# Attention and expert block on one core: where the four products with the values of a head group stand in TensorE's order

## The chip, the cores and the metric

One Trainium2 chip, one of its cores. The metric is the device time of one execution in microseconds (us), the median of several runs.

## The reference

The input x is 8 batches of 512 tokens of 128 channels. The block computes x = x + layernorm(attention(layernorm(x))) and then x = x + layernorm(experts(layernorm(x))).

The attention has 16 heads of 8 channels. For each batch and head, scores = q k^T * scale, a mask by chunks of 64 tokens sets the scores of earlier chunks and of later tokens in the own chunk to minus infinity, then softmax over the keys, then the product with the values, then the output projection:

```
scores = jnp.einsum('bqhd,bkhd->bhqk', q, k) * attn_scale[0]
scores = jnp.where(mask[None, None], -jnp.inf, scores)
attn = jax.nn.softmax(scores, axis=-1)
out = jnp.einsum('bhqk,bkhd->bqhd', attn, v).reshape(B, T, C)
```

The second half is a router with 16 experts of inner width 64, two of them chosen for each token, and a shared expert.

## The kernel before

The kernel is written engine by engine, each with its instructions in an order written out by hand, and semaphores between them. It has two phases: attention for all eight batches (to about 437 us of the profile), then the experts. The change is in the first.

A batch is worked on in four head groups of four heads, called A, B, C and D here. `iteration(b, tail, stage)` of TensorE writes the order for the four groups of batch b. Beside the attention of batch b it also does the rest of batch b-1 (`tail`: output projection, second layernorm, router logits) and the preparation of batch b+1 (`stage`: transposes of its normalised x, the q, k and v projections). The first batch has no tail, the last one no stage. The batches 1 to 6 are one hardware loop.

For each group there are four kinds of work on TensorE:

- **Ahead units** (`scores`, line 437, and their mask product, line 440), six in a group, called ahead unit 0 to 5 by their place m. They compute scores of a later group with queries on the partitions, for VectorE to take each query's maximum over the keys (`maxima`, line 933). They write two PSUM buffers `ps_a` in turn, so a unit waits until the maxima of the unit two before it are done (`maxes_done`). The unit and number of heads change with m; unit 2 is the smallest (512 columns), units 0 and 5 have 768, the others 1024.
- **Shift transposes** (`shift_rows`, line 453): the maxima of the next group, split by GpSimd (`split_shift`, lines 1289 and 1292), are brought to rows, and ScalarE copies them beside the queries (`place_shift`, line 735), so that the next scores come out with the maximum subtracted.
- **T units** (`scores_T`, line 470), eleven in a group, T0 to T10: scores with keys on the partitions, in two PSUM banks `ps_b` in turn. ScalarE takes the exponential of each (line 747) and writes it to `pt`. A T unit waits for the exponential two before it. T0 to T3 are key tile 3 (512 columns), T4 to T7 key tile 2 (384 columns), T8 and T9 key tile 1, T10 key tile 0.
- **Value blocks** (`values`, line 486), four in a group, k = 3, 2, 1, 0: the products of the exponentials of the group before with its values, in `ps_o`. A block has four products of 32 weight columns, one for each head, that lie in four column parts of the array and run at the same time; each is two passes, so the profile counts eight. Block k has 128(k+1) columns. Their semaphore is `pv_done`.

```
def values(b, g, k):
    if k == NT - 1:
        pe.wait_ge(v_placed, n + 1)
...
            pe.wait_ge(o_evacuated, n)
...
    pe.wait_ge(masks_done, n * 6 + (3 if k >= 2 else 6))
```

GpSimd masks the exponentials (`mask_exponentials`, lines 1273 and 1278) in two steps, one for key tiles 2 and 3 (blocks 3 and 2), late in the own group, and one for key tiles 0 and 1 (blocks 1 and 0), at the start of the next. The exponentials that overwrite `pt` wait for the blocks of the group before: exponential 0 for block 3, 4 for block 2, 8 for block 1, 10 for block 0. After exponential 7 ScalarE copies `ps_o` out (`evacuate_o`, line 752, waits for block 0) and then places the next shift. GpSimd's `place_v` (line 1259) in group A waits for block 0 as well. SyncE's loads of a group's q and k operands wait for T10.

VectorE has the six maxima of a group in order, and between them the pieces of the tail and the stage: in group A the low part of the transposed x (`split_lo`, line 913) behind maxima 0 and the statistics of the batch after next (`norm_stats`, lines 890 and 894) behind maxima 1; in group C the row added to the projection (`add_bo`, line 948) behind maxima 0, its statistics behind maxima 1, a normalisation (line 900) behind maxima 2 and another behind maxima 3, which waits for GpSimd's inverse deviation (`inverse_deviation`, lines 1247 and 1250).

Of the kernel before, what the change touches and what calls it, by code (L numbers as in the profile page):

```python
# [65 lines left out]
def exp_bank(v):  # L66

    return v % 2 if v < SHIFT_PLACE else (v + 1) % 2
# [16 lines left out]
def use_number(b, name):  # L85

    if b is None:
        return STAGE.index(name)
    after_prologue = len(STAGE)
    after_first = after_prologue + len(FIRST_USES)  # L90
    if isinstance(b, int) and b == 0:
        return after_prologue + FIRST_USES.index(name)
    if isinstance(b, int) and b == B - 1:
        return after_first + len(USES) * (B - 2) + LAST_USES.index(name)
    if isinstance(b, int) and b == B:
        return after_first + len(USES) * (B - 2) + len(LAST_USES) + TAIL.index(name)
    return b * len(USES) + (after_first - len(USES) + USES.index(name))
# [8 lines left out]
def follower(b, g, stage):  # L106

    if g < G - 1:
        return b, g + 1
    return (b + 1, 0) if stage else None  # L110


def units_ahead(b, g, stage, m):


    steps, u = (1, m + NU // 2) if m < NU // 2 else (2, m - NU // 2)
    if g + steps < G:
        return b, g + steps, u
    return (b + 1, g + steps - G, u) if stage else None
# [20 lines left out]
def block_kernel(nc, x, w_attn, cols, w13, w2, b13, gate_w, rows, be2, const, out):  # L140
    ctx = ExitStack()
    with ctx:
# [243 lines left out]
        def _(pe):  # L386
# [14 lines left out]
            def transpose_tiles(number, src):  # L401
                claim_misc(number)
                for t in range(NT):
                    last = nc.tensor.transpose(ps_m[:, P * t:P * t + P], src[:, t, :], ident)
                last.then_inc(misc_ready, 1)
# [15 lines left out]
            def scores(b, g, u):  # L421

                t, heads = MAX_UNITS[u]
                n6 = b * (G * NU) + (g * NU + u)
                if not (isinstance(b, int) and b == 0 and g == 0 and u < 2):
                    pe.wait_ge(maxes_done, n6 - 1)
                if u == 0:
                    pe.wait_ge(kq_in[g], b * (16 * GROUP_DMAS) + 16 * GROUP_DMAS)
                width = T - P * t
                pitch = 512 if width > 256 else width  # L430
                a = ps_a[u % 2]
                per_bank = T // pitch
                heads_of = [heads[i:i + per_bank] for i in range(0, len(heads), per_bank)]
                banks = [a[:, T * i:T * i + len(js) * pitch].rearrange("p (j k) -> p j k", k=pitch)
                         for i, js in enumerate(heads_of)]
                for bank, js in zip(banks, heads_of):
                    nc.tensor.matmul(bank[:, :, 0:width], qd[0:ROWS, g, P * t:P * t + P],  # L437
                                     km[0:ROWS, g, js[0]:js[-1] + 1, P * t:T], start=True, stop=False)
                for bank, js in zip(banks, heads_of):
                    last = nc.tensor.matmul(bank[:, :, 0:P], ident_bf[:, :],  # L440
                                            mask_bf[:, :].unsqueeze(1).broadcast_to([P, len(js), P]),
                                            start=False, stop=True)
                last.then_inc(scores_ready, 1)
# [12 lines left out]
            def scores_T(b, g, v):  # L456

                k, heads = EXP_UNITS[v]
                n = b * G + g
                if v == 0:  # L460
                    pe.wait_ge(shift_placed, n + 1)
                if v == SHIFT_PLACE + 1 and not (isinstance(n, int) and n == B * G - 1):
                    pe.wait_ge(shift_placed, n + 2)
                elif not (isinstance(n, int) and n == 0 and v < 2):

                    pe.wait_ge(exps_done, n * NV + (v if v == SHIFT_PLACE else v - 1))
                width = P * (k + 1)
                bank = ps_b[exp_bank(v)]
                for i, j in enumerate(heads):
                    last = nc.tensor.matmul(bank[:, i * width:i * width + width],  # L470
                                            km[0:ROWS_SHIFTED, g, j, P * k:P * k + P],
                                            qd[0:ROWS_SHIFTED, g, 0:width], start=True, stop=True)
                last.then_inc(st_ready, 1)

            def values(b, g, k):

                n = b * G + g
                if k == NT - 1:
                    pe.wait_ge(v_placed, n + 1)
                    if not (isinstance(n, int) and n == 0):  # L480
                        pe.wait_ge(o_evacuated, n)

                pe.wait_ge(masks_done, n * 6 + (3 if k >= 2 else 6))
                width = P * (k + 1)
                for j in range(HG):
                    last = nc.tensor.matmul(ps_o[32 * j:32 * j + VW, 0:width], vaug[:, k, HG * g + j, :],  # L486
                                            pt[:, k, j, T - width:T], start=k == NT - 1, stop=k == 0)
                last.then_inc(pv_done, 1)
# [20 lines left out]
            def iteration(b, tail, stage):  # L509
                def use(name):  # L510
                    return use_number(b, name)

                for g in range(G):
                    ahead = [units_ahead(b, g, stage, m) for m in range(NU)]
                    before = (b, g - 1) if g else (b - 1, G - 1)
                    has_before = tail or g > 0

                    def scores_ahead(m):
                        if ahead[m]:
                            scores(*ahead[m])  # L520

                    scores_ahead(0)
                    if has_before:
                        values(*before, 3)
                    scores_T(b, g, 0)
                    if g == 0 and stage:
                        pe.wait_ge(xn_ready, b + 2)
                        transpose_tiles(use("xT"), xn)
                    if g == 1 and tail:
                        o_transposes(b - 1, 2, use("otr2"))  # L530
                    if g == 2 and tail:
                        project_tokens(use("oproj"), 3, oT_hi, oT_lo)
                    scores_T(b, g, 1)
                    scores_ahead(1)
                    if g == 1 and stage:
                        project_T(use("q"), 0)
                    scores_T(b, g, 2)
                    if has_before:
                        values(*before, 2)
                    scores_T(b, g, 3)  # L540
                    scores_ahead(2)
                    if g == 1 and tail:
                        o_transposes(b - 1, 3, use("otr3"))
                    scores_T(b, g, 4)
                    if has_before:
                        values(*before, 1)
                    scores_T(b, g, 5)
                    scores_ahead(3)
                    if g == 1 and stage:
                        project_T(use("k"), 1)  # L550
                    scores_T(b, g, 6)
                    scores_ahead(4)
                    scores_T(b, g, 7)
                    if has_before:
                        values(*before, 0)
                    if follower(b, g, stage):
                        shift_rows(*follower(b, g, stage))
                    if g == 3 and tail:
                        pe.wait_ge(xf_ready, b)
                        transpose_tiles(use("xfT"), xf)  # L560
                    scores_T(b, g, 8)
                    if g == 0 and tail:
                        o_transposes(b - 1, 0, use("otr0"))
                    if g == 1 and tail:
                        transpose_tiles(use("onT"), on)
                    if g == 2 and stage:
                        project_tokens(use("v"), 2, xnT_hi, xnT_lo)
                    scores_ahead(5)
                    scores_T(b, g, 9)
                    if g == 0 and tail:  # L570
                        o_transposes(b - 1, 1, use("otr1"))
                    scores_T(b, g, 10)
                    if g == 3 and tail and stage:
                        logits(b - 1, use("logits"))
# [854 lines left out]
```

## Time and profile before

| | us |
|---|---|
| median of 3 runs | 670.86 (668.64 to 672.06) |
| profiled execution: span | 667.2 |
| profiled execution: own time | none given; its span stands for it |
| TensorE busy | 617.0 (92%) |
| VectorE busy | 472.8 (71%) |
| ScalarE busy | 361.6 (54%) |
| GpSimd busy | 306.2 (46%) |

The profile is of one execution. The span is from its first to its last instruction. Busy time counts matrix products, vector operations and so on, not waits. In a timeline a row is one instruction or several of the same kind in a row (x2, x8): start, how long they took together, engine, line, operation, output and input, and in brackets the idle time before it with what ended it. A product's record reaches past the start of the next one, since they are pipelined; the distance between two starts is what a step takes of TensorE's time. PE is TensorE, DVE VectorE, ACT ScalarE, POOL GpSimd. The granted clock is 1.00 at 2.4 GHz and 0.50 at 1.2 GHz.

### The profile page before, as it was taken

How to read it: one execution, taken by the hardware profiler on the slowest of the kernel's cores; microseconds unless marked ns; L12 is line 12 of the kernel's file. 1: busy time of each engine (PE TensorE's matmuls, PEld its weight loads, DVE VectorE, ACT ScalarE, POOL GpSimd, SP SyncE). 2: the span in 40 equal slices, each digit the busy share in tenths (PEclk: the TensorE clock that was granted, in tenths of full speed). 3: DMA queues.
4: the chain of work that ended last, by engine and by line, in shares of the span. 5: the costliest groups of instructions: out<-in, count | busy, mean ns of one | idle time of the engine just before them, and what ended most of it. 6: DMA issues, size and time to landing. Idle time of an engine off the chain costs nothing.

```text
span 667.2 us, 12435 instructions
## 1 busy us (share of the span) xinstructions
PE 617.0 (92%) x3688; PEld 383.9 (58%) x3688; DVE 472.8 (71%) x949; ACT 361.6 (54%) x641; POOL 306.2 (46%) x446
## 2 busy tenths in 40 slices
PE   3588999999999999999999998689999799999993
PEld 3354555656655655565656655356776466666662
DVE  3776767877867867877867878945778855665664
ACT  2056766756656656656656656434455344444441
POOL 5624343633633643643642633524554344554553
PEclk9999999999989989999999999689999999999998
DMA  8311211221121121221121140000110101101001
GB/s 271 86 33 25 48 25 38 36 57 38 32 56 37 34 55 33 38 55 36 34 55 38 33 119 1 0 32 0 33 59 21 48 1 47 49 0 47 16 0 32
DMA packets 20718, 28.35 MB, mean 42 GB/s; under 512 B 4273, under 2 KB 9041, under 8 KB 20561
## 3 DMA queue, kind: packets, MB, share of 16 engines
q1 hardware_dynamic: 20688, 28.00, 17.3%
q8 instruction: 14, 0.23, 0.1%
q14 instruction: 16, 0.12, 0.1%
HBM read 9.11 MB, written 6.29 MB: 23 GB/s over the span
## 4 chain that ended last, share of the span: by engine, by line
PE 71%; DVE 12%; POOL 6%; issue 5%; ACT 4%; DMA 1%; SPq 0%; POOLq 0%; ACTq 0%; DVEq 0%
PE ps_b L470 12%; PE ps_o L486 11%; PE ps_a L437 10%; PE ps_a L397 4%; PE ps_a L399 4%; PE ps_a L398 4%; PE ps_a L440 4%; DVE negmax L933 4%; PE ps_o L397 4%; PE ps_b L615 3%; PE ps_m L496 2%; DVE after L900 2%; PE ps_o L399 2%; PE ps_o L398 2%; POOL rstd L1250 2%
## 5 line engine op out<-in xcount | busy, mean ns | idle before, releaser
L747 ACT ACTIVATE pt<-ps_b 128x512 f32<-128x512 f32 (+1 forms) x352 | 191.7, 558 | 127.9 <-PE ps_b L470 124.1
L933 DVE TENSOR_REDUCE negmax<-ps_a 128x2 f32<-128x1024 f32 (+2 forms) x192 | 196.8, 1040 | 43.6 <-PE ps_a L440 41.5
L470 PE MATMUL ps_b<-qd,km 104*128 104x256 f32 (+3 forms) x512 | 168.3, 388 | 5.5 <-ACT pt L747 4.3
L1367 POOL TENSOR_TENSOR km<-pt,km 128x512 fp32r<-128x512 f32 x72 | 93.2, 1294 | 110.9 <-ACT km L837 109.9
L470 PEld LDWEIGHTS ps_b<-qd,km 104*128 104x128 f32 x512 | 85.1, 195 | 74.7 <-ACT pt L747 37.4
L437 PE MATMUL ps_a<-km,qd 96*128 96x512 f32 (+1 forms) x352 | 115.1, 402 | 9.8 <-DMA km<-qk_split 6.6
L1273 POOL TENSOR_SCALAR_AFFINE_SELECT pt<-pt 64x512 f32<-64x512 f32 x128 | 88.9, 694 | 75.9 <-ACT pt L747 56.1
L486 PE MATMUL ps_o<-pt,vaug 128*32 128x512 f32 (+3 forms) x1024 | 99.1, 462 | 2.3 <-POOL pt L1278 2.3
L830 ACT ACTIVATE pt<-ps_a,b13c 128x512 f32<-128x512 f32 x72 | 49.5, 689 | 81.4 <-PE ps_a L399 80.6
L1167 DVE SCALAR_TENSOR_TENSOR pt<-ps_a,b13c,pt 128x512 f32<-128x512 f32 x64 | 48.0, 750 | 53.3 <-PE ps_b L615 45.1
L437 PEld LDWEIGHTS ps_a<-km,qd 96*128 96x128 f32 x352 | 63.4, 199 | 14.9 <-issue 6.7
L440 PE MATMUL ps_a<-mask_bf,ident_bf 128*128 128x128 bf16 (+2 forms) x352 | 63.8, 257 | 0.0
L397 PE MATMUL ps_a<-xfT_hi,w_hi 128*128 128x512 f32 x144 | 60.1, 417 | 2.2 <-DVE pt L1170 2.2
L1289 POOL TENSOR_SCALAR shift<-negmax 128x16 fp32r<-128x16 f32 x32 | 7.2, 224 | 114.1 <-DVE negmax L933 114.1
L399 PE MATMUL ps_a<-xfT_hi,w_lo 128*128 128x512 f32 x144 | 58.2, 404 | 0.0
L398 PE MATMUL ps_a<-xfT_lo,w_hi 128*128 128x512 f32 x144 | 57.8, 401 | 0.0
L837 ACT ACTIVATE km<-pt 128x512 fp32r<-128x512 f32 x72 | 44.7, 621 | 12.4 <-DVE pt L1170 11.7
L440 PEld LDWEIGHTS ps_a<-mask_bf,ident_bf 128*128 128x128 bf16 x352 | 22.2, 101 | 47.1 <-issue 47.1
L1170 DVE TENSOR_TENSOR pt<-ps_b,pt 128x512 f32<-128x512 f32 x64 | 44.2, 691 | 2.2
L397 PE MATMUL ps_o<-km,w_hi 128*128 128x512 f32 x72 | 35.2, 489 | 4.5 <-POOL km L1367 4.5
L486 PEld LDWEIGHTS ps_o<-pt,vaug 128*32 128x32 f32 x1024 | 20.9, 109 | 31.2 <-issue 25.0
L1278 POOL MEMSET pt<- 64x512 f32 x64 | 33.2, 519 | 10.2 <-POOL pt L1273 10.2
(148 smaller groups left out, 868.2 us busy)
## 6 DMA issues: line engine op xcount, KB each, us to landing
qd<-qk_split SPq DMA_DIRECT2D x32, 128.0 KB
km<-qk_split SPq DMA_DIRECT2D x128, 32.0 KB
qd<-qk_split SPq DMA_DIRECT2D x32, 64.0 KB
km<-qk_split SPq DMA_DIRECT2D x128, 16.0 KB
xfT_kept<-xfs_hi SPq DMA_DIRECT2D x8, 256.0 KB, 2.1
xfT_kept<-xfs_lo SPq DMA_DIRECT2D x8, 256.0 KB, 2.2
xfT_hi<-xfT_kept SPq DMA_DIRECT2D x8, 256.0 KB, 3.1
xfT_lo<-xfT_kept SPq DMA_DIRECT2D x8, 256.0 KB, 3.4
```

Of the source, the lines that this page charges most:

```text
L397: nc.tensor.matmul(dst, lhs_hi, rhs_hi, start=start, stop=False)
L398: nc.tensor.matmul(dst, lhs_hi, rhs_lo, start=False, stop=False)
L399: return nc.tensor.matmul(dst, lhs_lo, rhs_hi, start=False, stop=stop)
L437: nc.tensor.matmul(bank[:, :, 0:width], qd[0:ROWS, g, P * t:P * t + P], km[0:ROWS, g, js[0]:js[-1] + 1, P * t:T], start=True, stop=False)
L440: last = nc.tensor.matmul(bank[:, :, 0:P], ident_bf[:, :], mask_bf[:, :].unsqueeze(1).broadcast_to([P, len(js), P]), start=False, stop=True)
L470: last = nc.tensor.matmul(bank[:, i * width:i * width + width], km[0:ROWS_SHIFTED, g, j, P * k:P * k + P], qd[0:ROWS_SHIFTED, g, 0:width], ...
L486: last = nc.tensor.matmul(ps_o[32 * j:32 * j + VW, 0:width], vaug[:, k, HG * g + j, :], pt[:, k, j, T - width:T], start=k == NT - 1, stop= ...
L747: nc.scalar.activation(pt[:, k, heads[0]:heads[0] + len(heads), T - width:T], src, ACT.Exp).then_inc(exps_done, 1)
L830: nc.scalar.activation(silu[p % 3], ps_h1[par], ACT.Silu, bias=b13c[:, 0, p:p + 1]).then_inc(silu_done, 1)
L933: nc.vector.tensor_reduce(negmax[:, g % 2, t, heads[0]:heads[0] + len(heads)], src, AX.X, ALU.max, negate=True).then_inc(maxes_done, 1)
L1273: nc.gpsimd.affine_select(out=v, in_=v, compare_op=ALU.is_ge, fill=0.0, base=0, pattern=[[0, 2], [0, HG], [1, CHUNK]], channel_multiplier= ...
L1367: nc.gpsimd.tensor_tensor(h_lo[p % 3], hbuf[p % 3], h_hi[p % 3].bitcast(F32), ALU.subtract).then_inc(h_split, 1)
```

## The change

TensorE's order in each group is changed, and nothing else. Block 2 moves from between T2 and T3 to directly behind block 3, ahead of T0. Block 1 moves from between T4 and T5 to directly ahead of block 0, behind T7 and ahead of the shift transposes. So the blocks stand as two runs of two. The last group of the last batch has its four blocks in the expert phase and is unchanged, and the first group of the first batch has none before it.

```
--- before.py
+++ after.py
@@ -522,6 +522,7 @@
                     scores_ahead(0)
                     if has_before:
                         values(*before, 3)
+                        values(*before, 2)
                     scores_T(b, g, 0)
                     if g == 0 and stage:
                         pe.wait_ge(xn_ready, b + 2)
@@ -535,15 +536,11 @@
                     if g == 1 and stage:
                         project_T(use("q"), 0)
                     scores_T(b, g, 2)
-                    if has_before:
-                        values(*before, 2)
                     scores_T(b, g, 3)
                     scores_ahead(2)
                     if g == 1 and tail:
                         o_transposes(b - 1, 3, use("otr3"))
                     scores_T(b, g, 4)
-                    if has_before:
-                        values(*before, 1)
                     scores_T(b, g, 5)
                     scores_ahead(3)
                     if g == 1 and stage:
@@ -552,6 +549,7 @@
                     scores_ahead(4)
                     scores_T(b, g, 7)
                     if has_before:
+                        values(*before, 1)
                         values(*before, 0)
                     if follower(b, g, stage):
                         shift_rows(*follower(b, g, stage))
```

## Rows read from the trace of the kernel before

**Rows 1.** The page, part 4: the chain that ended last, by engine.

```profile
PE 71%; DVE 12%; POOL 6%; issue 5%; ACT 4%; DMA 1%; SPq 0%; POOLq 0%; ACTq 0%; DVEq 0%
```

**Rows 2.** Windows, groups A, C: us, busy PE PEld DVE ACT POOL, clock, DMA.

```profile
285.31:296.84 11.53, 11.51 (x89) 6.71 (x87) 9.04 (x21) 7.43 (x14) 4.39 (x9) 1.00 0.30 79
...
309.64:322.67 13.03, 12.77 (x100) 8.15 (x99) 11.40 (x25) 8.10 (x15) 7.58 (x12) 1.00 0.26 45
```

**Rows 3.** Timeline of TensorE, group A: start, us, engine, line, operation.

```profile
285.31 1.06 PE L486 MATMUL ps_o<-pt,vaug 128*32 128x512 f32 x8
286.31 0.50 PE L470 MATMUL ps_b<-qd,km 104*128 104x512 f32 x1
286.64 0.60 PE L404 MATMUL ps_m<-cst,xn 128*128 128x128 f32 x4
...
287.93 0.47 PE L470 MATMUL ps_b<-qd,km 104*128 104x512 f32 x1
288.33 0.85 PE L486 MATMUL ps_o<-pt,vaug 128*32 128x384 f32 x8
289.11 0.50 PE L470 MATMUL ps_b<-qd,km 104*128 104x512 f32 x1
289.45 0.40 PE L437 MATMUL ps_a<-km,qd 96*128 96x512 f32 x1
...
289.74 0.53 PE L470 MATMUL ps_b<-qd,km 104*128 104x384 f32 x1
290.19 0.64 PE L486 MATMUL ps_o<-pt,vaug 128*32 128x256 f32 x8
290.76 0.44 PE L470 MATMUL ps_b<-qd,km 104*128 104x384 f32 x1
291.04 0.62 PE L437 MATMUL ps_a<-km,qd 96*128 96x512 f32 x2
...
291.61 0.43 PE L470 MATMUL ps_b<-qd,km 104*128 104x384 f32 x1
291.87 0.62 PE L437 MATMUL ps_a<-km,qd 96*128 96x512 f32 x2
```

**Rows 4.** Timeline of TensorE, start of group D.

```profile
323.67 0.73 PE L470 MATMUL ps_b<-qd,km 104*128 104x512 f32 x2
324.24 0.62 PE L437 MATMUL ps_a<-km,qd 96*128 96x512 f32 x2
```

**Rows 5.** Timeline of VectorE, group A.

```profile
287.96 0.69 DVE L913 SCALAR_TENSOR_TENSOR xnT_lo<-ps_m,xnT_hi 128x512 fp32r<-128x512 f32 x1 [0.92 <-ACT xnT_hi L713]
288.57 1.22 DVE L933 TENSOR_REDUCE negmax<-ps_a 128x4 f32<-128x1024 f32 x1
289.70 0.86 DVE L890 BATCH_NORM_STATS2 bst<-xall 128x6 f32 x4
...
291.01 0.66 DVE L933 TENSOR_REDUCE negmax<-ps_a 128x4 f32<-128x512 f32 x1
```

**Rows 6.** Timeline of VectorE, group C.

```profile
312.47 0.69 DVE L948 TENSOR_TENSOR after<-ps_m,row 128x512 f32<-128x512 f32 x1 [0.91 <-PE ps_m L399]
313.45 1.23 DVE L933 TENSOR_REDUCE negmax<-ps_a 128x4 f32<-128x1024 f32 x1 [0.29 <-PE ps_a L440]
...
319.00 1.82 DVE L900 TENSOR_SCALAR after<-after,mv,rstd 128x128 f32<-128x128 f32 x4 [0.29 <-POOL rstd L1250]
320.73 3.00 DVE L933 TENSOR_REDUCE negmax<-ps_a 128x2 f32<-128x1024 f32 x3
```

**Rows 7.** Timeline of GpSimd, group C.

```profile
317.94 1.02 POOL L1250 TENSOR_TENSOR rstd<-ve,halfneg 128x4 f32<-128x4 f32 x1
```

**Rows 8.** Timeline of TensorE, end of group C.

```profile
321.99 0.62 PE L437 MATMUL ps_a<-km,qd 96*128 96x384 f32 x2 [0.26 <-DVE negmax L933]
```

**Rows 9.** Timeline of ScalarE, two exponentials in a row.

```profile
308.94 1.09 ACT L747 ACTIVATE pt<-ps_b 128x512 f32<-128x512 f32 x2
```

**Rows 10.** Windows: the group A of an earlier batch.

```profile
183.55:196.67 13.12, 13.10 (x88) 7.37 (x87) 9.04 (x21) 7.54 (x14) 4.57 (x10) 0.87 0.26 70
```

More of the change, by code:

```diff
@@ L524, in iteration @@
                         values(*before, 3)
+                        values(*before, 2)
                     scores_T(b, g, 0)
@@ L537, in iteration @@
                     scores_T(b, g, 2)
-                    if has_before:
-                        values(*before, 2)
                     scores_T(b, g, 3)
@@ L544, in iteration @@
                     scores_T(b, g, 4)
-                    if has_before:
-                        values(*before, 1)
                     scores_T(b, g, 5)
@@ L554, in iteration @@
                     if has_before:
+                        values(*before, 1)
                         values(*before, 0)
```

## The prediction

> **What bounds the kernel now.** I read the chain of waits first, then the windows of single head groups, then the timelines of TensorE, VectorE, GpSimd and ScalarE inside two of them. The chain [rows 1] gives TensorE 71% of the time and VectorE 12%. The windows [rows 2] say how the two divide it. In group A TensorE is busy for all but 0.02 of 11.53 us while VectorE works 9.04 us, 78%. In group C VectorE works 11.40 of 13.03 us, 87%. An engine at 78 to 87% on average may have no slack at all inside a stretch. So the question is where in a group VectorE is late, not how busy it is.
>
> TensorE's timeline of a group A [rows 3] shows each step as the distance from its start to the next start. The value blocks take 1.00 us for 512 columns (k=3), 0.78 for 384 (k=2) and 0.57 for 256 (k=1): 0.21 us per 128 columns plus 0.15 us that doesn't depend on the size. The reader should also see what the blocks separate: two ahead units (line 437), whose maxima VectorE must have taken two units back before TensorE may write the same bank pair again.
>
> **Part 1, what grouping saves on TensorE.** From the start of T2 to the next ahead unit (287.93 to 289.45) it is 1.52 us with block 2 inside. Two T units that stand side by side take 0.57 us to the next step [rows 4]: 0.34 for the one behind a value block, so 0.23 for the other. T2 follows a mask product, where the 384-column T6 takes 0.26 us [rows 3], so 0.30 for T2's 512 columns, and T2 with T3 0.53. Block 2 in its present place costs 1.52 - 0.53 = 0.99 us. Behind block 3 it costs between 0.63 (all of the 0.15 is gone) and 0.78 (none is). The trace has no two blocks side by side; I take 0.69, since part of the 0.15 is the way out of a block, and one way out is dropped. Saved: 0.30 us, bounds 0.21 and 0.36. Block 1 likewise: 289.74 to 291.04 is 1.30 us, T4 and T5 alone are about 0.57 (0.40 behind the 512-column mask product, 0.17 for the second), so it costs 0.73 there and 0.42 to 0.57 beside block 0, taken 0.48. Saved: 0.25. That is 0.55 us a group, and 31 groups have blocks beside T units, so 17 us if nothing else were late.
>
> The Trainium skill, TensorEngine Tiling (Array Packing), section Key Properties, says that changing the tiling mode drains TensorE, while going from tile to tile doesn't. The trace agrees, by the 0.34 against 0.23 us of a T unit behind a block and beside another one. By that rule alone the result is the 17 us of the first rival.
>
> **Part 2, group A, where the saving turns into waiting.** VectorE's row [rows 5] begins behind TensorE's four transposes of xn, which start at 286.64 [rows 3]: ScalarE's copy, then xnT_lo at 287.96, the maxima of ahead unit 1 at 288.57, four statistics and their sums from 289.70, the maxima of unit 2 at 291.01, ended at 291.67. VectorE has no gap after 287.96. Ahead unit 4 must wait for the last and starts at 291.87 [rows 3], 0.20 us behind it. So the chain from the transposes' start to unit 4 is 291.67 - 286.64 + 0.06 (the way of the semaphore, estimated) = 5.09 us, and TensorE's own work there is 5.23. The change takes both blocks, 0.99 + 0.73 = 1.72 us, out of just this stretch. TensorE then has 3.51 us of work against a chain of 5.09: it waits 1.58 us, some of it already before T3 to T5 for exponentials, the rest before unit 4. The sum of group A: +0.69 (block 2 ahead of T0 and of the transposes) - 1.72 + 1.58 + 0.48 (block 1 behind T7) = **+1.03 us**. Bounds: +0.9 with both blocks at their cheaper ends; +1.2 at the dearer ones.
>
> **Part 3, group C.** Here the chain binds already. The projection ends, VectorE adds the row at 312.47, takes the maxima of unit 1 at 313.45, statistics and unit 2, waits for GpSimd's power (line 1250, 317.94 to 318.96) [rows 7], normalises from 319.00 and takes the maxima of unit 4 at 320.73 [rows 6]. TensorE waits for these before the next group's unit 0 at 321.99 [rows 8]. All of it hangs on the projection and unit 1, both of which stand behind block 2 after the change. Whatever is taken out behind them only lengthens the wait. Group C: **+0.69 us** (bounds 0.63 and 0.78); block 1 beside block 0 is covered by that wait, and would cost 0.48 without it.
>
> **Part 4, groups B and D.** TensorE bounds them, but ScalarE paces T units that stand close. A T unit waits for the exponential two before it, and back-to-back exponentials start 1.09 - 0.60 = 0.49 us apart [rows 9]. From T2 to T5 TensorE has 0.30 + 0.23 + 0.28 (unit 2) + 0.40 = 1.21 us left; exponential 3, which T5 needs, ends at least 0.48 (T2 and the way to ScalarE) + 0.49 + 0.60 + 0.05 = 1.62 us after T2's start. Some 0.4 us of the 0.55 go back into waiting, in B less, because its projections lie between the T units. I take -0.2 for B and -0.25 for D (bounds 0 and -0.55 each).
>
> **What costs nothing.** Block 2 needs the same mask step of GpSimd as block 3, so it adds no wait. Block 1 needs the later mask step and now comes later. The exponentials that overwrite the blocks' operands (4 and 8) find them done earlier or just before. ScalarE's evacuation and GpSimd's placing of v wait for block 0, which comes 0.48 us later behind T7; that is the same delay that T8 and the next block 3 have, so no one gains on them. SyncE's loads wait for T10 alone. No DMA, copy or instruction is added.
>
> **The sum.** A full batch: 1.03 - 0.2 + 0.69 - 0.25 = +1.27 us. Five such batches: +6.3. The seventh batch has no statistics in group A (there 1.31 us of VectorE's chain is gone, and with it most of the wait): A about 0, so +0.2. The first batch has three groups with blocks and none of the chains: -0.3. In the last batch VectorE's chain from the projection on is delayed by block 2, +0.7, and the other groups give 0.4 back: +0.3. Together +6.5 us. Last, the clock: one group A had a mean granted clock of 0.87, which is a quarter of its time at the 1.2 GHz level, and took 13.12 us instead of 11.53 [rows 2, 10], so such a stretch costs 1.6 us. Waits of TensorE can bring more of them; I count one more, bounds none and five. Sum: +8.1 us on the profiled span of 667.2, which makes 675.3. The page gives that execution no time of its own; the median of the runs, 670.86, is 3.7 above the span, and the same sum on it gives **679.0 us**.
>
> **The rivals.** (1) The saving arrives whole: VectorE keeps up because the maxima move forward with their units. Then 17 to 18 us go and the time is about 653 us. For it: TensorE's 71% of the chain, and that its wait for maxima even in group C is only 0.26 us today [rows 1, 8]. Against it: the gapless 287.96 to 291.67 in group A. It holds from the point at which 1.72 us can leave the stretch before unit 4 with less than 0.55 us of wait in return. Chance 0.12. (2) Savings and waits cancel: groups B and D and the edges give more than I took (their bound, -0.55 each, makes -1.1 a batch), group A's chain starts earlier than the row shows, and no slow stretch comes: 670.9 us, within 3.3. Chance 0.22. (3) The waits of groups A and C bring a stretch at 1.2 GHz in each of the five full batches: 5 x 1.6 on top of +6.5, or 685.4 us. For it: one group A of the present kernel fell to that level without any wait of such length [rows 10]. Against it: the same group of another batch, with the same waits, stayed at a granted clock of 1.00 [rows 2]. Chance 0.14. My forecast, 672 to 684 us, has 0.52.
>
> **How the numbers follow.** Slower by over 0.5% (about what a measurement of this kernel can tell from no change) is above 674.2 us: forecast and rival 3, with a little of rival 2, 0.68. Within 0.5%: 0.20. Faster: 0.12. The range leaves out rival 1 and the far end of rival 3: 667.5 to 687.
>
> **What would show it.** Right: in group A, unit 4 of line 437 starts about 0.06 us behind the maxima of unit 2, with a TensorE wait near 1 us on VectorE there, and group A takes 12.5 us or more; group C takes 13.6 to 13.8 with the wait moved before unit 4 or unit 0; B and D are 0.1 to 0.4 shorter; TensorE's waits for line 933 come to over 10 us in all; blocks 3 and 2 together take near 1.69 us. Wrong: group A under 11.5 us (VectorE was not the limit), or blocks 3 and 2 under 1.6, or group C unchanged, which would mean that its chain doesn't hang on the projection.

## The result and the profile after

The changed kernel takes 678.94 us (median of 4 runs, 677.34 to 681.30), the kernel before 671.46 beside it (4 runs): the ratio is 1.0113, with a 95% interval of 1.0064 to 1.0163. It is slower by 7.5 us, where 8 were forecast. The profiled execution took 681.3 us, its span is 679.3. Ratios here and below leave out runs more than 1.5% above the fastest of their kernel, which touches only two of the ten runs of "block 1 only" (674.09 and 676.91 us).

The page of the changed kernel: span, busy time of TensorE and VectorE, the chain that ended last, and three groups of instructions (busy us, mean ns, idle time before them and what ended it). Lines of VectorE have moved up by two: 931 is the former 933.

```profile
span 679.3 us, 12435 instructions
...
PE 613.6 (90%) x3688; PEld 391.2 (58%) x3688; DVE 473.5 (70%) x949; ACT 360.4 (53%) x641; POOL 305.0 (45%) x446
...
PE 66%; DVE 14%; issue 7%; ACT 6%; POOL 5%; DMA 1%; SPq 1%; DVEq 0%; ACTq 0%; POOLq 0%
...
L931 DVE TENSOR_REDUCE negmax<-ps_a 128x2 f32<-128x1024 f32 (+2 forms) x192 | 195.9, 1039 | 34.9 <-PE ps_a L440 33.0
...
L437 PE MATMUL ps_a<-km,qd 96*128 96x512 f32 (+1 forms) x352 | 116.9, 407 | 17.4 <-DVE negmax L931 10.0
...
L486 PE MATMUL ps_o<-pt,vaug 128*32 128x512 f32 (+3 forms) x1024 | 88.0, 464 | 2.9 <-POOL pt L1276 2.9
```

TensorE is busy for less time in a longer span, and the chain has lost 5 points of TensorE [rows 1]. The value blocks (line 486) went from 99.1 to 88.0 us of busy time: the saving is real. What came instead stands in the waits, the whole run's list for TensorE (total, times, longest):

```profile
PE ps_a L437 <- DVE negmax L931: 10.0, 20, 1.1
...
PE ps_m L496 <- DVE qk_split L918: 3.8, 6, 0.6
```

Neither stood at that size before: the kernel before waited 2.9 us in 8 places for the maxima, and never for the q projection's low part. The forecast had named over 10 us for the first; 10.0 is at the edge of that. The windows of groups A to D of batch 5 (as in [rows 2]: length, busy time by engine, granted clock) say where:

```profile
291.99:304.56 12.57, 11.75 (x88) 6.97 (x86) 9.25 (x21) 7.48 (x14) 4.38 (x9) 1.00 0.27 72
304.56:317.56 13.00, 12.37 (x95) 8.11 (x93) 8.30 (x12) 8.36 (x17) 4.75 (x10) 1.00 0.08 17
317.56:331.23 13.67, 12.90 (x100) 8.44 (x99) 11.39 (x25) 8.08 (x15) 7.12 (x12) 1.00 0.23 41
331.23:343.04 11.81, 11.30 (x88) 7.05 (x86) 9.40 (x22) 7.49 (x14) 6.71 (x15) 1.00 0.18 34
```

Against 11.53, 12.80, 13.03 and 11.93 us before, A is 1.04 longer, B 0.20, C 0.64, and D 0.12 shorter. In batches 2 to 5 the lengths repeat within 0.05 us, apart from the groups with a stretch at the lower clock, so one batch can be read for all. Group A of batch 6, which has no statistics, is 11.56 us, as before (11.52).

TensorE in group A, which answers to [rows 3]:

```profile
291.99 1.71 PE L486 MATMUL ps_o<-pt,vaug 128*32 128x512 f32 x16
293.63 0.51 PE L470 MATMUL ps_b<-qd,km 104*128 104x512 f32 x1
293.98 0.60 PE L404 MATMUL ps_m<-cst,xn 128*128 128x128 f32 x4
...
295.28 1.03 PE L470 MATMUL ps_b<-qd,km 104*128 104x512 f32 x2
296.14 0.40 PE L437 MATMUL ps_a<-km,qd 96*128 96x512 f32 x1
...
296.44 0.99 PE L470 MATMUL ps_b<-qd,km 104*128 104x384 f32 x2
...
299.05 0.73 PE L437 MATMUL ps_a<-km,qd 96*128 96x512 f32 x2 [0.71 <-DVE negmax L931]
...
300.07 0.86 PE L486 MATMUL ps_o<-pt,vaug 128*32 128x256 f32 x16
300.86 0.38 PE L453 MATMUL ps_b<-cst,shift 128*8 128x128 f32 x2
```

Sixteen passes in one row are blocks 3 and 2: 293.63 - 291.99 = 1.64 us together, where they took 1.78 apart. T2 and T3 are one row of two. Then unit 4 stands at 299.05 after 0.71 us of idle time, ended by VectorE. VectorE in the same stretch, which answers to [rows 5]:

```profile
295.29 0.69 DVE L911 SCALAR_TENSOR_TENSOR xnT_lo<-ps_m,xnT_hi 128x512 fp32r<-128x512 f32 x1 [1.58 <-ACT xnT_hi L711]
295.90 1.22 DVE L931 TENSOR_REDUCE negmax<-ps_a 128x4 f32<-128x1024 f32 x1
297.03 0.86 DVE L888 BATCH_NORM_STATS2 bst<-xall 128x6 f32 x4
...
298.33 1.79 DVE L931 TENSOR_REDUCE negmax<-ps_a 128x4 f32<-128x512 f32 x2
```

It has the same four pieces without a gap, shifted with the transposes. The maxima of unit 2 (the first of the row of three) end at 298.33 + 0.66 = 298.99, and unit 4 starts 0.06 us behind them. The list's price of the forecast, a distance of 5.09 us from the transposes' start to unit 4, is 299.05 - 293.98 = 5.07.

Group C, where TensorE now waits twice, once in the group and once at its end [rows 8], with VectorE's part from unit 1 on [rows 6]:

```profile
325.18 0.73 PE L437 MATMUL ps_a<-km,qd 96*128 96x512 f32 x2 [0.50 <-DVE negmax L931]
...
330.55 0.62 PE L437 MATMUL ps_a<-km,qd 96*128 96x384 f32 x2 [0.22 <-DVE negmax L931]
```

```profile
322.02 1.23 DVE L931 TENSOR_REDUCE negmax<-ps_a 128x4 f32<-128x1024 f32 x1 [0.30 <-PE ps_a L440]
323.16 0.86 DVE L888 BATCH_NORM_STATS2 bst<-after 128x6 f32<-128x128 f32 x4
...
324.47 0.66 DVE L931 TENSOR_REDUCE negmax<-ps_a 128x4 f32<-128x512 f32 x1
```

The maxima of unit 2 end at 325.13 and unit 4 starts at 325.18. So the first of the two waits, the longer one, is ended by maxima that stood behind the statistics, before the normalisation that waits for GpSimd comes up at all. The forecast's Part 3 followed only the second wait; its signs allowed for unit 4 or unit 0, and it is both.

In group B a wait appears that the forecast did not have. TensorE, and VectorE's row that ends it:

```profile
309.32 0.39 PE L440 MATMUL ps_a<-mask_bf,ident_bf 128*128 128x512 bf16 x1
310.34 0.66 PE L496 MATMUL ps_m<-cst,o_raw 128*128 128x128 f32 x4 [0.63 <-DVE qk_split L918]
```

```profile
309.53 0.75 DVE L918 SCALAR_TENSOR_TENSOR qk_split<-ps_m,col,qk_split 128x512 fp32r<-128x512 f32 x1 [0.20 <-ACT qk_split L720]
```

The transposes behind unit 2 write the PSUM bank that the q projection has just filled, and VectorE must have read it first (309.53 + 0.75 = 310.28). Block 2 used to lie in that time.

### The profile page after: what moved, and what is told of

Same layout as the page of the kernel before. It is cut to its first block, busy times and chain, and to the rows that moved or that the text cites. A ratio compares the mean times of both kernels' runs of the same rounds, so it can differ in the third digit from the quotient of the medians.

```text
span 679.3 us, 12435 instructions
## 1 busy us (share of the span) xinstructions
PE 613.6 (90%) x3688; PEld 391.2 (58%) x3688; DVE 473.5 (70%) x949; ACT 360.4 (53%) x641; POOL 305.0 (45%) x446
## 4 chain that ended last, share of the span: by engine, by line
PE 66%; DVE 14%; issue 7%; ACT 6%; POOL 5%; DMA 1%; SPq 1%; DVEq 0%; ACTq 0%; POOLq 0%
PE ps_o L486 11%; PE ps_b L470 9%; PE ps_a L437 9%; DVE negmax L931 4%; PE ps_a L397 4%; PE ps_a L399 4%; PE ps_a L398 4%; PE ps_o L397 4%; PE ps_b L613 3%; PE ps_a L440 3%; PE ps_m L496 2%; PE ps_o L399 2%; PE ps_o L398 2%; DVE bst L888 2%; ACT pt L745 2%
## 5 line engine op out<-in xcount | busy, mean ns | idle before, releaser
L745 ACT ACTIVATE pt<-ps_b 128x512 f32<-128x512 f32 (+1 forms) x352 | 187.7, 558 | 130.4 <-PE ps_b L470 126.6
L470 PE MATMUL ps_b<-qd,km 104*128 104x256 f32 (+3 forms) x512 | 159.8, 378 | 7.5 <-ACT pt L745 4.9
L437 PE MATMUL ps_a<-km,qd 96*128 96x512 f32 (+1 forms) x352 | 116.9, 407 | 17.4 <-DVE negmax L931 10.0
L1271 POOL TENSOR_SCALAR_AFFINE_SELECT pt<-pt 64x512 f32<-64x512 f32 x128 | 88.6, 692 | 70.8 <-ACT pt L745 51.3
L470 PEld LDWEIGHTS ps_b<-qd,km 104*128 104x128 f32 x512 | 83.7, 193 | 51.6 <-ACT pt L745 26.3
L486 PE MATMUL ps_o<-pt,vaug 128*32 128x512 f32 (+3 forms) x1024 | 88.0, 464 | 2.9 <-POOL pt L1276 2.9
L437 PEld LDWEIGHTS ps_a<-km,qd 96*128 96x128 f32 x352 | 61.1, 198 | 26.2 <-DVE negmax L931 15.6
L486 PEld LDWEIGHTS ps_o<-pt,vaug 128*32 128x32 f32 x1024 | 27.9, 112 | 41.0 <-issue 31.3
```

Source lines behind the costliest of these rows:

```text
L745: nc.scalar.activation(pt[:, k, heads[0]:heads[0] + len(heads), T - width:T], src, ACT.Exp).then_inc(exps_done, 1)
L1271: nc.gpsimd.affine_select(out=v, in_=v, compare_op=ALU.is_ge, fill=0.0, base=0, pattern=[[0, 2], [0, HG], [1, CHUNK]], channel_multiplier= ...
```

## The experiments

Group lengths in us are the distances between the starts of two blocks 3 in the timeline, from batch 5 or the next one wholly at full clock. A batch is the sum of the four. Each ratio is to runs of the kernel before that were taken beside the kernel in the row; their medians were 671.46 us for the changed kernel, 671.19 for the next four rows, 670.73 for the four after these and 671.51 for the last three, so two medians of different rows are compared only through their ratios.

| kernel | A | B | C | D | batch | median us | ratio to before |
|---|---|---|---|---|---|---|---|
| before | 11.53 | 12.80 | 13.03 | 11.93 | 49.3 | 671.46 | |
| changed | 12.57 | 12.99 | 13.67 | 11.81 | 51.0 | 678.94 | 1.0113 (1.0064 to 1.0163) |
| block 2 only | 12.13 | 13.32 | 13.67 | 11.85 | 51.0 | 680.30 | 1.0138 (1.0085 to 1.0191) |
| block 1 only | 11.92 | 12.56 | 13.00 | 11.92 | 49.4 | 670.14 | 0.9959 (0.9925 to 0.9994) |
| changed, A's statistics earlier | 11.58 | 12.99 | 13.64 | 11.82 | 50.0 | 679.44 | 1.0134 (1.0079 to 1.0189) |
| block 2 behind transposes, projection | 12.56 | 13.00 | 13.95 | 11.83 | 51.3 | 681.35 | 1.0152 (1.0099 to 1.0205) |
| block 2 behind unit 1 | 11.92 | 12.98 | 13.01 | 11.83 | 49.7 | 676.71 | 1.0076 (1.0048 to 1.0104) |
| changed, three VectorE moves | 11.58 | 13.00 | 12.45 | 11.83 | 48.9 | 672.73 | 1.0034 (1.0000 to 1.0068) |
| before, three VectorE moves | 11.54 | 12.82 | 12.53 | 11.93 | 48.8 | 671.13 | 1.0001 (0.9968 to 1.0035) |
| block 1 only, three VectorE moves | 11.54 | 12.58 | 12.50 | 11.91 | 48.5 | 664.86 | 0.9901 (0.9867 to 0.9935) |
| that with logits ahead of T10 | 11.53 | 12.56 | 12.51 | 12.15 | 48.8 | 668.59 | 0.9956 (0.9938 to 0.9973) |
| changed, moves, B's block 2 in place | 11.58 | 12.59 | 12.45 | 11.83 | 48.5 | 664.27 | 0.9890 (0.9860 to 0.9920) |
| that with logits ahead of T10 | 11.57 | 12.59 | 12.45 | 12.07 | 48.7 | 670.28 | 0.9963 (0.9934 to 0.9991) |

Six batches at the table's lengths don't add up to the measured times: per batch the changed order with three VectorE moves is 0.4 us shorter than the kernel before, 2.6 us in six, and its runs are 2 us longer; with block 2 behind unit 1 it is 0.45 us longer, 2.7 us in six, and its runs are 5 to 6 us longer. The table's groups are those at full clock alone. They show what an edit does to its stage; for the whole kernel the measured time decides.

**Block 2 alone, block 1 alone.** In `iteration`, one block back in its old place:

```diff
 scores_T(b, g, 4)
+if has_before:
+    values(*before, 1)
 scores_T(b, g, 5)
...
-values(*before, 1)
 values(*before, 0)
```

for block 2 only, and for block 1 only

```diff
 values(*before, 3)
-values(*before, 2)
...
 scores_T(b, g, 2)
+if has_before:
+    values(*before, 2)
 scores_T(b, g, 3)
```

> Block 2 alone is moved to the head; block 1 stays between T4 and T5. My theory (the head position of block 2 delays the two VectorE chains, and what is taken out behind it is waited for): group A +0.5 us (0.66 at the head, 0.99 out of the stretch, 0.85 of new wait), group C +0.65 with nothing for block 1, group B about +0.3, group D about 0; that is +1.4 a full batch and 678 us, all but the whole loss of the change. Rival (both blocks carry like shares of the loss): half of it, 674 to 675 us.

> Block 1 alone is moved beside block 0; block 2 stays between T2 and T3. Theory: group A +0.3 us (0.73 out of the stretch before ahead unit 4, 0.59 of new wait, 0.46 in the tail), group C 0 (its chain starts before the block and ends behind it), B and D -0.1 each; +0.1 a batch, so 671 to 672 us. Rival (like shares): 674 to 675 us. Rival (the saving of 0.25 us for each group arrives when the head is left alone): 663 us.

Block 2 alone carries the whole loss: a batch of 51.0 us, 680.3 us. Block 1 alone is level by its groups (49.4) and by its runs: the interval's end is at 0.9994, and with the two longest runs counted in, the mean is 0.2% below the kernel before. In A it adds 0.39 us: 0.73 left the stretch, 0.43 came at the tail, so about 0.69 came back as wait. B gains 0.24. The rival of equal shares is out. With block 2 only, B loses 0.52 us, more than the 0.3 that was expected, from the same wait for the q projection (3.8 us in six batches in that kernel's list too).

**The statistics of group A, earlier on VectorE.** In VectorE's `iteration`:

```diff
 if m == 0:
+    if g == 0 and stage_norm:
+        norm_stats(0, b + 2, x_tile(b + 2))
     if g == 0 and stage:
...
 if m == 1:
...
-    if g == 0 and stage_norm:
-        norm_stats(0, b + 2, x_tile(b + 2))
```

> The changed kernel with the four statistics of group A moved on VectorE from behind maxima 1 to behind maxima 0, where it idles. Theory: the wait of TensorE before ahead unit 4 of group A goes, group A falls from 12.57 to about 11.5 us as the one without statistics (batch 6) does, in five batches: 673.5 us, groups B to D unchanged. Rival (group A is paced by ScalarE's exponentials or by the transposes): A falls by less than 0.4 us and the time stays at 677 us or above.

By the group the expectation held to 0.1 us: A fell from 12.57 to 11.58 and no other moved. TensorE starts unit 4 right behind T6, with no idle time:

```profile
294.91 0.42 PE L470 MATMUL ps_b<-qd,km 104*128 104x384 f32 x1
295.17 0.63 PE L437 MATMUL ps_a<-km,qd 96*128 96x512 f32 x2
```

By the time of the runs it missed: 679.44 us, not 673.5. Five groups A at 1 us less are 5 us that the runs don't show. Two windows of this kernel's groups A, of batch 3 and batch 5 (length, busy times, granted clock in the seventh place), show where they went in the profiled executions:

```profile
185.69:198.88 13.19, 13.08 (x88) 7.28 (x86) 9.06 (x21) 7.47 (x14) 4.38 (x9) 0.87 0.26 70
289.01:300.59 11.58, 11.45 (x89) 6.97 (x87) 9.37 (x21) 7.49 (x14) 4.39 (x9) 1.00 0.30 79
```

A quarter of the first is at 1.2 GHz, for 1.6 us. In the profile of this kernel the groups A of batches 3, 4, 6 and 7 have such a piece, and group B of batch 0 a longer one (15.33 us against 13.46); in the changed kernel's only the groups A of batches 2 and 7 have one. The four runs' mean granted clock is 0.950 here and 0.957 in the changed kernel. From the first block 3 of batch 1 to that of batch 7 this kernel's profile has 304.78 us and the changed kernel's 306.60, 1.8 less and not 5; the pieces at 1.2 GHz cost 4.8 us in it and 1.6 in the other, and that is the rest. Why the pieces come stays open. Each of those in the groups A begins within 0.7 us of the group's start, and in the group D before it TensorE's records show one wait of more than 0.05 us, 0.46 us for an exponential, in the kernel before as in these two, and in batches without such a piece as well. The waits that the change made inside A and C don't stand right before them.

**Where block 2 must stand for the chains to start in time.** Block 2 ahead of T1, behind the transposes (A) and the projection (C):

```diff
 values(*before, 3)
-values(*before, 2)
+if g % 2:
+    values(*before, 2)
...
+if has_before and g % 2 == 0:
+    values(*before, 2)
 scores_T(b, g, 1)
 scores_ahead(1)
```

> The changed kernel with block 2 behind the transposes of group A and behind the projection of group C (ahead of T1), no longer beside block 3 there; in B and D nothing changes. Theory (what the head costs is the delay of the transposes and of the projection, not the order of blocks as such): the chains start 0.65 us earlier, groups A and C fall to about 11.9 and 13.0 us and the time to about 670.5 us, although two entries into the value blocks come back. Rival (the loss is in the stretch that has become short between T2 and T5): A and C stay within 0.2 us, time 678 us or above.

This miss was the useful one: A stayed at 12.56 and C rose to 13.95. VectorE and TensorE in its group A:

```profile
295.32 0.69 DVE L914 SCALAR_TENSOR_TENSOR xnT_lo<-ps_m,xnT_hi 128x512 fp32r<-128x512 f32 x1 [0.92 <-ACT xnT_hi L714]
296.56 1.23 DVE L934 TENSOR_REDUCE negmax<-ps_a 128x4 f32<-128x1024 f32 x1 [0.55 <-PE ps_a L440]
```

```profile
294.54 0.85 PE L486 MATMUL ps_o<-pt,vaug 128*32 128x384 f32 x8
...
295.66 0.63 PE L437 MATMUL ps_a<-km,qd 96*128 96x512 f32 x2
...
299.72 0.73 PE L437 MATMUL ps_a<-km,qd 96*128 96x512 f32 x2 [0.52 <-DVE negmax L934]
```

The low part of the transposes is done in time, with 0.55 us to spare before the maxima of unit 1, which start 0.90 us behind unit 1's own start (295.66); from there on it is the chain of the changed kernel, and TensorE waits 0.52 us before unit 4 again. The transposes were no longer late; unit 1 was. The next kernel moved the block one step further:

```diff
-if has_before and g % 2 == 0:
-    values(*before, 2)
 scores_T(b, g, 1)
 scores_ahead(1)
+if has_before and g % 2 == 0:
+    values(*before, 2)
```

> As the run with block 2 ahead of T1 in groups A and C, but one step further: block 2 directly behind ahead unit 1 there (B and D as in the changed kernel). That run moved the transposes and the projection ahead of the block and gained nothing, so my theory of what the head delays was wrong in one point: the chains need ahead unit 1 as well as the transposes, and unit 1 still stood behind the block. Theory now: with unit 1 ahead of the block, A falls from 12.56 to 11.9 and C from 13.96 to 13.0 us; 672 to 674 us. Rival (it is the bare stretch from T2 to T5, paced by ScalarE and the double buffer, wherever block 2 stands ahead of it): A stays above 12.3 and C above 13.6, 679 us or above.

A is 11.92 and C 13.01 us, both as expected to 0.02. The 0.39 us that A keeps over the kernel before is what block 1 alone adds. VectorE there goes from the low part to the maxima without a gap:

```profile
286.08 0.69 DVE L914 SCALAR_TENSOR_TENSOR xnT_lo<-ps_m,xnT_hi 128x512 fp32r<-128x512 f32 x1 [0.92 <-ACT xnT_hi L714]
286.69 1.21 DVE L934 TENSOR_REDUCE negmax<-ps_a 128x4 f32<-128x1024 f32 x1
```

So a block ahead of unit 1 is what loses in C, and 0.65 of the 1.04 us in A; the bare stretch from T2 to T5 loses nothing of that. The median, 676.7 us, is above the 672 to 674 that were named, and the ten runs reach from 673.5 (the profiled one) to 678.6. This part of the time is not explained.

**Both chains eased.** Three moves on VectorE: A's statistics as above, and in group C

```diff
 if m == 1:
...
-    if g == 2 and tail:
-        dve.wait_ge(misc_evacuated, use("oproj") + 1)
-        norm_stats(1, b - 1, tile_in(att))
 if m == 2:
...
+    if g == 2 and tail:
+        dve.wait_ge(misc_evacuated, use("oproj") + 1)
+        norm_stats(1, b - 1, tile_in(att))
...
 if m == 3:
...
-    if g == 2 and tail:
-        normalise(1, b - 1, tile_in(att), attn_n, attn_normed)
+if m == 4 and g == 2 and tail:
+    normalise(1, b - 1, tile_in(att), attn_n, attn_normed)
```

> The changed kernel with three pieces of VectorE's work moved: the statistics of group A behind maxima 0; in group C the statistics behind maxima 2 (were behind 1) and the normalisation that waits for GpSimd behind maxima 4 (was behind 3). Theory (two VectorE chains behind ahead unit 1 cost the change its saving): at full clock group A 11.55 and group C about 12.6 us (13.65 in the changed kernel), B 13.0 and D 11.8 as there, so a batch of 48.9 us against 51.0; the time is 665 to 668 us if as few stretches at 1.2 GHz fall in as in the kernel before, and up to 5 us more if they come in most batches, as they did with the statistics alone moved. Rival (C is held by something else): C stays above 13.3 us and the time above 675.

> The kernel before with the same three moves on VectorE, blocks where they were. Theory: there the chains hardly bind, so the groups stay within 0.1 us except C, 13.0 to about 12.75; batch 49.1 against 49.3 us, time 669 to 671 us. Rival (the moves are a gain of their own, whatever the order of the blocks): a batch below 48.6 us, 665 us or less.

> Block 1 alone beside block 0, block 2 in its old place, with the same three moves on VectorE. Theory: A 11.5, B 12.6 (12.57 without the moves), C 12.7, D 11.8 us, a batch of 48.6, time 665 to 668 us plus what the clock takes; this would be the fastest or level with the changed kernel with the same moves. Rival (block 1's tail costs in A and C once nothing covers it): batch 49.2 or above, 670 us.

With the changed order C falls from 13.67 to 12.45 us. VectorE has maxima 1 and 2 in one row and comes to the normalisation after maxima 4, and TensorE reaches units 4 and 0 with no idle time:

```profile
314.29 1.82 DVE L931 TENSOR_REDUCE negmax<-ps_a 128x4 f32<-128x1024 f32 x2 [0.28 <-PE ps_a L440]
316.02 0.86 DVE L888 BATCH_NORM_STATS2 bst<-after 128x6 f32<-128x128 f32 x4
...
317.33 1.10 DVE L898 TENSOR_SCALAR xn<-xall,mv,rstd 128x128 f32 x4
318.35 2.35 DVE L931 TENSOR_REDUCE negmax<-ps_a 128x2 f32<-128x1024 f32 x2
320.62 1.20 DVE L898 TENSOR_SCALAR after<-after,mv,rstd 128x128 f32<-128x128 f32 x4
```

```profile
316.78 0.63 PE L437 MATMUL ps_a<-km,qd 96*128 96x512 f32 x2
...
321.67 0.56 PE L437 MATMUL ps_a<-km,qd 96*128 96x384 f32 x2
```

That shows VectorE's two chains as the cause of 1.0 us in A and 1.2 in C. The kernel before gains 0.50 us in C from the same moves, more than the 0.28 expected, and its time doesn't move (1.0001). So of the 1.2 us the change's own loss is the 0.64: with the moves its C is 0.08 us shorter than the old order's, and its A 0.04 longer. C's statistics and its normalisation were moved together, so their shares are not told apart. With the moves, the changed order (48.9) is still no shorter than the old one (48.8), since B is 0.18 longer, and its time, 672.73 us, is above the 665 to 668 that were named: its profile has pieces at 1.2 GHz in the groups A of batches 2, 4, 6 and 7, where that of the kernel before has them in batches 3 and 4. Block 1 alone is the shortest (48.5) and 1.0% faster by its runs.

**Group B and the logits.** In two kernels block 2 goes back between T2 and T3 in group B only (`if g != 1` at the head, `if has_before and g == 1` behind T2), and in two the logits go ahead of T10:

```diff
-scores_T(b, g, 10)
 if g == 3 and tail and stage:
     logits(b - 1, use("logits"))
+scores_T(b, g, 10)
```

> The changed kernel with the three VectorE moves, and block 2 back between T2 and T3 in group B alone. Theory (in B the transposes behind ahead unit 2 wait for VectorE's part of the q projection, which block 2 covered): B falls from 13.00 to 12.58 us, the length it has with block 1 alone moved; A 11.57, C 12.43, D 11.83 stay; batch 48.4 against 48.8; 670 us where the run without it had 672.7. Rival (B is longer for the delay of its first transposes): B stays above 12.9.

> The fastest so far (block 1 alone moved, three VectorE moves) with the router logits ahead of T10 in group D, where TensorE waits about 0.5 us for an exponential. Theory: group D falls from 11.91 to about 11.4 us and nothing else moves; 3 us less in six batches, 662 us, more if fewer stretches at 1.2 GHz fall in behind group D. Rival (the logits wait for the low part of the transposed values, which VectorE has ready no earlier): D stays within 0.1 us, 665 us.

> The same with the router logits ahead of T10 in group D. Theory: D 11.83 to about 11.4 us, batch 48.0, 3 us less than the run without it. Against the fastest one with the same logits: if grouping is worth anything once its two chains and group B are eased, this one is 0 to 3 us faster; if the half-clock stretches fall in more often behind its more crowded groups, it is slower at equal group lengths.

B falls to 12.59, to 0.01 us what was expected, and the kernel takes 664.27 us (0.9890), where 670 were expected. It and block 1 alone with the three moves (0.9901) beat both kernels and can't be told from each other. The logits missed in both kernels: D rose to 12.15 us (from 11.91) and to 12.07 (from 11.83) instead of falling to 11.4. The second of them was to be 0 to 3 us faster than the first and is not (0.9963 against 0.9956). TensorE at the end of D:

```profile
327.18 0.48 PE L470 MATMUL ps_b<-qd,km 104*128 104x256 f32 x2
328.35 0.28 PE L504 MATMUL ps_m<-gw_split,xfs_hi 128*128 128x32 f32 x1 [0.69 <-DVE xfs_lo L912]
...
329.27 0.64 PE L470 MATMUL ps_b<-qd,km 104*128 104x128 f32 x4
```

The logits wait 0.69 us for VectorE's low part of the transposed values, and T10, which waited only 0.46 us in the kernel without this move, now stands behind them. The rival named that very wait.

## Why the prediction was right, and where it wasn't

**Group A.** +1.03 us forecast, +1.04 measured, by the mechanism named: unit 4 starts 0.06 us behind the maxima of unit 2. Easing that chain alone took the 1.0 us away again. The size of the wait fits too: 5.07 us less the 3.51 of TensorE's own work (the forecast's estimate) is 1.56, of which 0.71 stands before unit 4 and the rest before T3 to T5, each of which starts 0.05 us behind the end of the exponential two before it. The sign of a wait near 1 us on VectorE was too high for that reason.

**Blocks side by side.** 1.69 us forecast for blocks 3 and 2, 1.64 measured. Blocks 1 and 0 take 300.86 - 300.07 = 0.79 us, where 0.48 + 0.36 were counted. Of two blocks side by side, the second one's fixed 0.15 us goes almost whole. The Trainium skill, TensorEngine Tiling (Array Packing), section Key Properties, says that changing the tiling mode drains TensorE; the trace agrees, by the 0.14 us less for each pair. The 17 us that the first rival had from this rule alone did not come.

**Group C.** +0.69 forecast, +0.64 measured. The head's price was right, but one link was not: of "All of it hangs on the projection and unit 1", only unit 1 is what held the chain. Moving the projection ahead of the block gave nothing, and the longer wait (0.50 us) is ended by the maxima behind the statistics, where the forecast followed the chain through the normalisation behind GpSimd (0.22).

**Group B.** Here the forecast failed: -0.2 against +0.2 us, in every batch. Its step said that B's projections lie between the T units and soften the exponentials' pace. It missed that the transposes behind unit 2 share the projection's PSUM bank and wait for VectorE to read it.

**Group D.** D gave 0.12 us where 0.25 were counted, by the mechanism named, which had been priced too low. D has no wait for VectorE, so the exponentials can be read there. TensorE of the changed kernel, one exponential of ScalarE in it, and TensorE of the kernel before:

```profile
334.05 0.99 PE L470 MATMUL ps_b<-qd,km 104*128 104x512 f32 x2
...
335.24 0.93 PE L470 MATMUL ps_b<-qd,km 104*128 104x384 f32 x2
336.01 0.63 PE L437 MATMUL ps_a<-km,qd 96*128 96x512 f32 x2
```

```profile
334.59 0.60 ACT L745 ACTIVATE pt<-ps_b 128x512 f32<-128x512 f32 x1
```

```profile
324.85 0.50 PE L470 MATMUL ps_b<-qd,km 104*128 104x512 f32 x1
...
328.00 0.62 PE L437 MATMUL ps_a<-km,qd 96*128 96x512 f32 x2
```

Exponential 2 ends at 334.59 + 0.60 = 335.19 and T4 starts at 335.24. In the changed kernel T2 to T5 of this group all start 0.05 us behind the exponential two before them; in the kernel before only T2 does, and T3 to T5 have 0.5 us and more to spare. From T2 to unit 3 it is 1.96 us (334.05 to 336.01) where it was 3.15 (324.85 to 328.00): 1.19 us less, though 1.72 of block work left. The other 0.53, where the forecast's Part 4 had some 0.4, came back as wait for exponentials. With 0.64 more at the head and 0.43 at the tail that is the -0.12. TensorE's list of waits doesn't show it (4.9 us for exponentials in 12 places, 4.3 in 10 before), since a product's record reaches on to the next start.

So a full batch cost 51.05 - 49.29 = 1.76 us and not 1.27.

**The sum.** Batch 6 cost 0.75 us where 0.2 were counted, so batches 1 to 6 came out 3.0 us dearer by their groups than the forecast had them, and the one more stretch at 1.2 GHz (1.6 us) was a guess that the profiles neither confirm nor deny: in batches 1 to 6 the changed kernel's profile has one group A with such a piece, the other's two, and batch 7 has one more. That waits of TensorE bring these pieces, which the forecast put forward, no run here shows. From the first block 3 of batch 1 to that of batch 7 the two profiles are 306.60 and 298.65 us long, 7.95 apart; ahead of that they differ by another 1.2 us and behind it by 2.8, 12.0 in all, while the medians differ by 7.5. So the steps that were 3 us too cheap are hidden by the scatter of the runs, and that 679.0 stands beside 678.94 is luck. What the forecast had right is the direction, the chain in group A and the size to some 4 us.

**The rivals.** That the saving arrives whole is out by the waits, and not on account of VectorE alone: with its chains eased and B in place a batch is 48.45 us against 48.82 for the old order with the same moves, 0.4 us of the 1.9 that the forecast's prices give (0.55 in A, C and D, 0.25 in B). The exponentials take the rest, as far as the traces show: in that kernel T3 to T5 of A, T4 and T5 of C and T2 to T5 of D start 0.05 or 0.06 us behind the exponential they wait for, and in the old order only T2 of D. From T2 to unit 3 the waits give back 0.56, 0.54 and 0.53 us of the forecast's 1.72 in A, C and D, 1.6 in all, about what is missing. That is read from the traces; no run made ScalarE faster to try it. That the savings cancel the waits is out by the interval. That every batch brings a stretch at 1.2 GHz didn't happen.

## What to carry to other kernels

Before moving work on the busiest engine, list for each stretch between two of its hand-overs the chain of the other engines that must fit there. A block that looks like filler may be the cover of such a chain, and a block put ahead of a hand-over delays all that hangs on it. Group like with like behind the hand-over that starts the longest chain, and first move the second engine's unhurried work out of that chain. A shared buffer makes a chain as well: ask who has to read it before the next writer.

## What the runs showed of the hardware that was not expected

Of two blocks of four column-tiled products side by side, the second loses nearly all its fixed cost: 0.14 us of the 0.15 go (1.78 to 1.64 us for blocks 3 and 2, 0.93 to 0.79 for 1 and 0). And on this kernel an edit of a few us is blurred by the clock: the kernel before ran from 666.3 to 675.7 us in 25 runs, the shortest at a mean granted clock of 0.975 and the longest at 0.939, and a group A with a quarter of its time at 1.2 GHz is 1.3 to 1.7 us longer. Such a piece came after a group in which the longest wait that TensorE's records show was 0.46 us. The lengths of groups at full clock repeat to 0.05 us, and were the better measure of each step.
